# A macaron attention block on one core: the first pair's operands computed in place, one PV bank for both quads of a half, and the last PV chunk between the next half's first angle sets

**Profile.** The page is one execution under the profiler, slowest core; times in us unless marked ns, Lnnn a source line. Parts: engine busy times, 40 slices in busy tenths (PEclk is TensorE's granted clock), DMA queues, the critical chain, the costliest instruction groups (busy, mean ns, idle before and its releaser), DMA issues.

```text
span 3072.5 us, 30937 instructions
## 1 busy us (share of the span) xinstructions
PE 2121.9 (69%) x8193; PEld 1079.3 (35%) x8193; DVE 2751.3 (90%) x2412; ACT 2906.7 (95%) x2091; POOL 239.3 (8%) x347
## 2 busy tenths in 40 slices
PE   2767777766767766767766667776677766677764
PEld 2433334333334333334333334333334333333331
DVE  3799899899999999899999999989999999889785
ACT  1899999999999999999999999999999999999995
POOL 1010100101010000100101010000100101010000
PEclk9999899999999999899999999989999999989996
DMA  4555555444555445555444555445555444555320
GB/s 80 147 108 110 110 123 126 91 104 106 110 129 116 96 101 111 109 122 126 92 102 106 110 129 117 96 100 111 109 122 128 92 101 103 110 127 118 80 64 20
DMA packets 101193, 327.32 MB, mean 107 GB/s; under 512 B 37787, under 2 KB 38818, under 8 KB 78498
## 3 DMA queue, kind: packets, MB, share of 16 engines
q1 hardware_dynamic: 73410, 243.81, 33.2%
q0 software_dynamic: 27360, 82.66, 15.9%
q10 hardware_dynamic: 384, 0.39, 0.0%
HBM read 216.08 MB, written 103.55 MB: 104 GB/s over the span
## 4 chain that ended last, share of the span: by engine, by line
ACT 51%; issue 23%; DVE 15%; PE 6%; SPq 3%; ACTq 1%; DMA 0%; DVEq 0%; POOL 0%; POOLq 0%
ACT sins L995 37%; DVE acc L1334 14%; ACT acc L1002 12%; PE ps L688 4%; PE ps L680 2%; ACT L1002 1%; SPq L429 1%; SPq L384 1%; ACTq L993 1%; SPq L377 0%; ACT hc L1008 0%; SPq L417 0%; PE ps L616 0%; ACT wa L1015 0%; SPq L419 0%
## 5 line engine op out<-in xcount | busy, mean ns | idle before, releaser
L995 ACT ACTIVATE sins<-ps 128x1536 f32<-128x1536 f32 (+1 forms) x1728 | 2313.8, 1498 | 55.2 <-DVE acc L1334 29.5
L680 PE MATMUL ps<-qt,kt 128*128 128x512 f32 x5120 | 1655.2, 433 | 609.0 <-ACT sins L995 557.7
L1334 DVE SCALAR_TENSOR_TENSOR acc<-acc,ratio,sins 128x2048 f32<-128x2048 f32 x768 | 1753.3, 2348 | 0.0
L680 PEld LDWEIGHTS ps<-qt,kt 128*128 128x128 f32 x5120 | 841.4, 190 | 1324.2 <-ACT sins L995 1172.5
L1334 DVE SCALAR_TENSOR_TENSOR acc<-sins,ratio 128x2048 f32<-128x2048 f32 x256 | 591.6, 2343 | 62.5 <-ACT sins L995 62.5
L688 PE MATMUL ps<-acc,v_s 128*32 128x512 f32 x2048 | 324.2, 754 | 292.5 <-ACT acc L1002 290.7
L1002 ACT ACTIVATE acc<-acc,alpha_s 128x2048 f32<-128x2048 f32 x256 | 490.9, 1991 | 0.4
L688 PEld LDWEIGHTS ps<-acc,v_s 128*32 128x32 f32 x2048 | 55.7, 121 | 549.1 <-ACT acc L1002 429.5
L1216 DVE COPY o_sb<-ps 128x512 f32<-128x512 f32 x64 | 44.3, 692 | 132.4 <-ACT sins L995 98.1
L895 POOL DMA_DIRECT2D q_image<-q_hi x60 | 35.1, 584 | 1378.7 <-DMA kt<-k_image 1325.8
L898 POOL DMA_DIRECT2D k_image<-k_sp x180 | 100.7, 567 | 3.9 <-issue 3.9
(11 more groups left out here) (125 smaller groups left out, 734.8 us busy)
## 6 DMA issues: line engine op xcount, KB each, us to landing
qt<-q_image SPq DMA_DIRECT2D x504, 320.0 KB, 5.9
q_image<-q_hi POOLq DMA_DIRECT2D x60, 640.0 KB, 12.6
kt<-k_image SPq DMA_DIRECT2D x252, 128.0 KB, 6.8
k_image<-k_sp POOLq DMA_DIRECT2D x180, 128.0 KB, 15.8
q_image<-q_lo POOLq DMA_DIRECT2D x30, 640.0 KB, 13.1
oT_scratch<-o_sb SPq DMA_DIRECT2D x256, 16.0 KB
hc<-oT_scratch SPq DMA_DIRECT2D x16, 256.0 KB, 2.7
xc<-x_scratch SPq DMA_DIRECT2D x16, 256.0 KB, 2.8
```

Source lines behind the costliest of these rows:

```text
L680: mm = nc.tensor.matmul(ps[:, (s % SETS) * BANKS_SET + i, :], kt[:, slot, a, P * kb:P * (kb + 1)], qt[:, slot, f, :], start=True, stop=True)
L995: act.activation(ring[:, at:at + hi - lo, :], ps[:, bank:bank + hi - lo, :], ACT.Sin, scale=-TWO_PI_DOWN).then_inc(b_sin, 1)
L1334: ins = nc.vector.scalar_tensor_tensor(out=acc[:, unit, :], in0=before, scalar=ratio[:, h, f - 1:f], in1=sins[:, m % SINS, :], op0=ALU.mul ...
```

**Old kernel.**

| | before |
|---|---|
| median of 3 runs | 3071.57 us (3071.43 to 3076.71) |
| profiled execution, its own time | 3074.34 us |
| its span in the profile | 3072.5 us |
| mean granted TensorE clock | 0.931 |
| ScalarE (ACT) busy | 2906.7 us, 95% |
| VectorE (DVE) busy | 2751.3 us, 90% |
| TensorE matmul (PE) busy | 2121.9 us, 69% |
| sines on ScalarE, 1728 | 2313.8 us, 1498 ns each |
| additions on VectorE, 1024 | 2344.9 us, 2343 to 2348 ns each |

**Task.**

```python
x = x + 0.5 * ffn(layernorm(x))          # ffn: tanh(x @ W1 @ W2 @ W3 + bias)
x = x + attention(layernorm(x))          # x: (16, 512, 128), 16 heads of 8
x = x + 0.5 * ffn(layernorm(x))

def attention(x):
    q, k, v = (x @ W.T + b for each)     # (16, 16 heads, 512, 8)
    sim = q @ k.T / sqrt(8) / (abs(temperature) + 0.1)
    scores = sum over 5 frequencies of alpha[h, f] * sin(2 * pi * sim / freq[f] + phi[h, f])
    w = sigmoid(scores)
    w = w / (w.sum(-1) + 1e-10)
    return layernorm(w @ v @ Wo.T + bo) * gamma + beta
```

**Patch.** Row 0's first pair gets its `kt` and `qt` from projections with expanded weights, rounded and combined by VectorE in the place where the angle products read them, with no transfer; pair 1 is put together by transfers as before, its keys and the keys of the image by GpSimd. The loads of the weights are reordered, and work of row 0 is moved to later positions. PV of both quads of a half goes to one bank: the heads' values lie such that a quad's product fills half of each group of 32 rows, and one copy per half replaces two. The last of the eight chunks of a half's PV (four matmuls) is cut in two column halves, which follow angle sets 2 and 3 of the next half.

```diff
+            def first_keys(a):
+                side = slice(P // 2 * a, P // 2 * (a + 1))
+                nc.vector.scalar_tensor_tensor(out=kt[side, 0, a, :], in0=xk_x[side, :], scalar=cst[side, C_KALL:C_KALL + 1],
+                                               in1=rounded[side, NF, :], op0=ALU.mult, op1=ALU.subtract).then_inc(x_k, 1)
+            def first_queries(f):
+                round_first(f, xq_x, lo_x[:, f:f + 1])
+                dve.wait_ge(x_m, f + 2)
+                nc.vector.scalar_tensor_tensor(out=qt[:, 0, f, :], in0=xq_x, scalar=all_x[:, f:f + 1],
+                                               in1=rounded[:, f, :], op0=ALU.mult, op1=ALU.subtract).then_inc(x_q, 1)
+            dve.wait_ge(x_kps, 1)
+            nc.vector.tensor_scalar(xk_x, ps[:, BK_B, :], bqk_x[:, 1:2], None, ALU.add).then_inc(x_take, 1)
+            round_first(NF, xk_x, cst[:, C_KLO:C_KLO + 1])
+            first_keys(0)
+            nc.vector.tensor_scalar(xq_x, ps[:, BK_A, :], bqk_x[:, 0:1], None, ALU.add).then_inc(x_take, 1)
+            first_queries(0)
+            first_keys(1)
+            first_queries(1)
             take_keys(0, BK_B)
             take_queries(0)
+            first_queries(2)
             split(0, first=True)
+            first_queries(3)
+            first_queries(4)
             first_normalise(1, 1)
-            copy_values(0, 0, V_FIRST)
...
# SyncE: what is issued for row 0
-            first_pair_constants(0)
             first_pair_constants(1)
             sp.wait_ge(b_step, SPLIT_STEPS)
-            first_pair_queries(0)
             first_pair_queries(1)
-            write_image(0, 0)
-            write_image(0, 1)
+            for part in range(HALVES):
+                write_queries(0, part)
...
# TensorE
-            def attend(b, q, t):
-                bank = (BK_B, BK_A)[q % QPH]
+            def attend(half, q, t, cols=slice(0, L), ends=True):
                 for g in range(G):
-                    mm = nc.tensor.matmul(ps[R * g:R * (g + 1), bank, :], v_s[:, t, q * G + g, :],
-                                          acc[:, (q % QPH) * G + g, L * t:L * (t + 1)],
-                                          start=(t == 0), stop=(t == TC - 1))
+                    at = (half * UNITS + g * QPH) * R + RQ * q
+                    mm = nc.tensor.matmul(ps[R * g:R * (g + 1), BK_B, cols], v_flat[:, t, at:at + R],
+                                          acc[:, q * G + g, L * t + cols.start:L * t + cols.stop],
+                                          start=(q == 0 and t == 0), stop=(q == QPH - 1 and t == TC - 1 and ends))
...
                     for s in range(SETS, SETS_HALF):
                         angle_set(b, half, s)
+                        if s < SETS + 2 and not (first and half == 0):
+                            attend_last(1 - half, s - SETS)
...
-                    for t in range(TC):
-                        attend(b, QPH * half + 1, t)
+                    for t in range(TC if end else TC - 1):
+                        attend(half, 1, t)
...
# VectorE: one copy of PV per half
-            def copy_pv(b, q):
-                nc.vector.tensor_copy(o_sb[:, slot, :], ps[:, (BK_B, BK_A)[slot], :]).then_inc(b_o, 1)
+            def copy_pv(b, half):
+                dve.wait_ge(b_pv, b * NQ + QPH * (half + 1) + PV_CREDIT)
+                nc.vector.tensor_copy(o_sb[:, half, :], ps[:, BK_B, :]).then_inc(b_o, 1)
...
                 def second_half(m):
                     if m == 1:
-                        copy_pv(b, 1)
                         if not first:
                             normalise_x2(b)
+                        copy_pv(b, 0)
...
-                copy_pv(b, 0)
                 add_sines(b, 1, second_half)
...
-                copy_pv(b, 2)
...
# SyncE: ten stores follow a half's one copy, where five followed each quad's
+            def store_heads(i, half):
+                for q in range(QPH):
...
```

More of the change, by code:

```diff
@@ L14 @@
 R = P // G
+RQ = R // 2
 HALVES = 2
@@ L46, in constants @@
     c[0:2, C_BG], c[0:2, C_BB] = (-1, 1), (0, 1)
+    a, sign, part = np.arange(P) // (2 * R), np.arange(P) // R % 2, np.arange(P) // HD % (R // HD)
+    const, minus = part == 3, np.where(sign == 1, -1.0, 1.0)
+    for row in range(P):
+        if const[row]:
+            c[a[row], C_SELX + row] = r[row] < 2
+        else:
+            c[HD * a[row] + r[row], C_EXP + row] = 1.0
+    for to, of in ((C_PHIGX, C_PHIG), (C_PHIBX, C_PHIB), (C_MROWX, C_MROW)):
+        c[:, to] = np.where(const, c[:, of], 0)
+    c[:, C_QLO] = part == 1
+    c[:, C_QHL] = ~const
+    c[:, C_KLO] = np.where(part == 2, minus, 0)
+    c[:, C_KALL] = np.where(const, np.where(sign == 1, c[:, C_KC1], c[:, C_KC0]), minus)
+    c[:, C_ONE] = const
     return c
@@ L86, in build @@
         phi_s = sb("phi_s", [P, NF])
+        phi_gx = sb("phi_gx", [P, NF], F32R)
+        phi_x = sb("phi_x", [P, NF])
+        lo_x = sb("lo_x", [P, NF])
+        all_x = sb("all_x", [P, NF])
         ones = sb("ones", [P, P])
@@ L169, in build @@
         VH = D // HALVES
-        s_w = sem("weights_loaded")
+        s_ident = sem("identity_loaded")
+        s_cst = sem("other_constants_loaded")
+        s_w1, s_w2, s_w3 = (sem(f"ffn_weight_{n}_loaded") for n in (1, 2, 3))
+        s_wqk = sem("query_key_weights_loaded")
+        s_wvo = sem("value_output_weights_loaded")
+        s_bias = sem("bias_rows_loaded")
+        s_qkps = sem("query_key_weights_in_psum")
         s_const = sem("consts_loaded")
@@ L180, in build @@
         s_tab_step = sem("setup_table_step")
-        s_setup = sem("setup_done")
+        s_setup = sem("query_key_weights_copied")
+        s_brow = sem("bias_rows_split")
+        x_kps = sem("first_pair_keys_in_psum")
+        x_qps = sem("first_pair_queries_in_psum")
+        x_take = sem("first_pair_biased")
+        x_m = sem("first_pair_rounded")
+        x_k = sem("first_pair_keys_ready")
+        x_q = sem("first_pair_queries_ready")
         f_x = [sem(f"first_x_loaded_{r}") for r in range(FIRST)]
@@ L235, in build @@
         b_o = sem("b_pv_copied")
-        b_st = [sem(f"b_heads_stored_{slot}") for slot in range(QPH)]
+        b_st = [sem(f"b_heads_stored_{half}") for half in range(HALVES)]
         b_den = sem("b_denominators_loaded")
@@ L274, in by_token, with by_head, by_bank_row @@
             return ps[:, bank, :].rearrange("p (t d) -> p t d", t=TC)
+        def by_head(src, half):
+            return src[:, VH * half:VH * (half + 1)].rearrange("p (q g d) -> p q g d", q=QPH, g=G)
+        def by_bank_row(dst, half):
+            return dst[:, VH * half:VH * (half + 1)].rearrange("p (g q d) -> p q g d", g=G, q=QPH)
         block = ctx.enter_context(nc.Block())
@@ L297, in build @@
         PAIR_DMAS = 6
-        FIRST_DMAS = 32
+        FIRST_DMAS, FIRST_KEY_DMAS = 20, 12
+        KEY_STEPS = 6
+        QUERY_IMAGE, KEY_IMAGE = 3, 6
         LAST = B - 1
@@ L361, in _ @@
             sp.dma_start(bqk[:, 1:2], bk.rearrange("(p a) -> p a", a=1)).then_inc(s_const, 16)
+            for n, w in enumerate((Wv, Wo)):
+                sp.dma_start(wnat[:, 2 + n, :], w).then_inc(s_wvo, 16)
             sp.dma_start(xa[:, :, :], x[FIRST].rearrange("(p t) d -> p t d", t=TC)).then_inc(a_x, 16)
[L364 to L367, removed]
             def write_queries(n, part):
@@ L396, in load_pair @@
                 if pair % PAIRS_HALF == 0 and isinstance(n, int) and n == 0:
-                    sp.wait_ge(b_img0[pair // PAIRS_HALF], IMAGE_DMAS * 16)
+                    sp.wait_ge(b_img0[pair // PAIRS_HALF], QUERY_IMAGE * 16)
+                    sp.wait_ge(b_img0k[pair // PAIRS_HALF], KEY_IMAGE * 16)
                 elif pair % PAIRS_HALF == 0:
@@ L428, in first_pair_queries @@
                             to = P // 2 * a + R * c + HD * at
-                            sp.dma_start(qt[to:to + HD, pair, :, :].bitcast(F32).rearrange("r f l -> r (f l)"), src).then_inc(b_first[pair], 16)
+                            sp.dma_start(qt[to:to + HD, pair, :, :].bitcast(F32).rearrange("r f l -> r (f l)"), src).then_inc(b_first, 16)
             sp.wait_ge(s_ones, 5)
-            first_pair_constants(0)
+            sp.wait_ge(s_staged, 3)
             first_pair_constants(1)
+            sp.dma_start(q_d[:, 3 * HD:R].rearrange("h r f l -> h r (f l)"), q_const.rearrange("p f l -> p (f l)")).then_inc(b_cst, 16)
+            for c in range(2):
+                sp.dma_start(k_d[:, c, 3 * HD:R, :], k_const[:, c, :]).then_inc(b_cst, 16)
             sp.wait_ge(b_step, SPLIT_STEPS)
-            first_pair_queries(0)
             first_pair_queries(1)
@@ L438, in _ @@
                 sp.sem_inc(b_ld[slot], PAIR_DMAS * 16)
-            write_image(0, 0)
-            write_image(0, 1)
+            for part in range(HALVES):
+                write_queries(0, part)
             sp.wait_ge(b_cst, IMAGE_CONSTS * 16)
[L442 to L449, removed]
+            sp.wait_ge(b_img0[0], QUERY_IMAGE * 16)
```

(184 more changed lines are left out.)

218 lines of the change are left out of this document (110 added, 108 removed).

**Effect.** The edit saved 0.96% of the run time.

| | before | after |
|---|---|---|
| median | 3072.1 us (3071.43 to 3076.71, 4 runs) | 3042.97 us (3041.86 to 3046.48, 4 runs) |
| ratio, 95% interval | | 0.9904 [0.989, 0.9918] |
| span of the profiled execution | 3072.5 us | 3040.1 us |
| mean granted TensorE clock | 0.931 | 0.923 |

A forecast was written before the change was run, and what follows sets the result against it. The prediction took ScalarE to bound the kernel, busy 95% of the span. It summed 3071.6 - 41 (start) - 14 (between halves) + 2 (end) = 3018.6 us: predicted 3019 us, range 3004 to 3040.

The forecast's parts named there:

- The start: Row 0's first half: pair 0 computed in place lets the half's last addition end near 130 us instead of 171.6; 41 us gained.
- the first sine: Start of row 0 on ScalarE: with pair 0 computed in place, it runs near 30 us instead of 82.0 us.
- the first addition: VectorE in row 0: additions begin once split, other operands and ratios are made, near 48 us instead of 88.
- VectorE set the pace: Row 0 from near 80 us: VectorE's additions at 2.3 us each set the pace, the half's last ending near 130 us.
- What follows the first sine: Row 0: pair 1 needs 12 issues of 1.6 us after the split, near 60 us; image writes and pair 2's load near 80.
- Between halves: Boundaries between halves: moving the last PV chunk behind the next set removes nearly all ScalarE's angle-product wait; 14 us over 31 boundaries.
- The wait of 24.4 us behind VectorE: ScalarE's waits behind VectorE: the 24.4 us stay, since the saved copies are off its stretch of additions.
- The end: After the last copy: ten stores follow instead of five, which take 1.9 us; 2 us added.
- The way to slower: Each half's second sine: one bank's copy delays VectorE's first additions 2.5 us, 78 us in 31 halves, ending near 3110; slower 0.04.

**Why the prediction was wrong.**

**The start: forecast 41 us, measured 19 us.** This is the term that failed, and it is the whole miss; the step of it that failed is the first sine. The prediction held that computing pair 0's operands in place brings the first sine from 82 us to near 30 us. The operands are ready at 26.6 us, but the first sine runs at 63.3 us. The main cause of the measured outcome is that TensorE's first angle product waits on the semaphore of loaded pairs, `b_ld`, as every pair's does, and SyncE still gives that semaphore's first increment only behind the twelve transfers of pair 1's queries, at 60.3 us. The change took pair 0's wait for its transfers away and left the other wait on the same line of work. I counted operations and transfers and didn't follow each wait of the first product to the instruction that releases it. The trace of the kernel before had already named it:

```profile
78.96 2.90 PE L680 MATMUL ps<-qt,kt 128*128 128x512 f32 x6 [38.85 <-SPq L438]
```

Line 438 of that kernel is the same increment, behind all 24 query transfers, while the last of pair 0's own twelve was issued by 61.4 us. So the first product moved from 79.0 to 60.3 us for another reason than the prediction gave: twelve transfers fewer stand ahead of the increment, and the first of those left is issued at 38.1 us instead of 43.7. Moving the increment alone in the kernel before was not tried.

The late first sine is enough for the whole shortfall. The prediction had the first addition near 48 us and the half's last one done near 130 us, 82 us later. Measured were 69.9 us and 151.9 us, 82 us apart, with VectorE idle for 4.0 us of them: once it had sines, VectorE set the pace, as the prediction said. With the two increments moved ahead of pair 1's transfers and nothing else changed, the first sine ran at 29.3 us and the kernel took 3032.3 us, 11 us less; with them moved about 14 us later the kernel took 3055.4 us, 12 us more.

**What follows the first sine: forecast near 60 us for pair 1 and near 80 us for pair 2, measured with the early increment 65.9 and 92.6 us.** This step was too small as well, and the late increment hid it. With the increment early, the first addition came 26 us earlier, at 44.1 us, but the last one ended at 139.9 us, only 12 us earlier and not at 130. VectorE's waits for sines in that stretch of row 0, first with the whole change (26.3 us of them ahead of the first addition), then with the early increment, us in total, times, longest us:

```profile
DVE acc L1457 <- ACT sins L1075: 30.3, 5, 26.3
```

```profile
DVE acc L1457 <- ACT sins L1075: 15.0, 6, 4.1
```

These are 4.0 us against 15.0 us of idle time between the additions, and three additions beside GpSimd's work took 2.7 us more than elsewhere. The prediction counted pair 1 from the end of SyncE's issues; they ended at 60.5 us, and the queries landed 5 us later. The image of the first heads, which pair 2's load must wait for, landed at 76 us in each of the three kernels with the early increment, whether its writes were issued from 46 or from 61 us. Then the load took 16 us, among the writes of the other heads, and 9 us without them. With six of pair 1's transfers on another queue and the later heads' writes behind the load, the last addition ended at 132.3 us and the kernel took 3023.7 us, 5 us from the forecast. Why the first heads' writes take until 76 us was not settled: with the later heads' writes put off they landed no earlier. Two things stay untested: a kernel that cuts or splits these writes, and one without the writes of the key image, which GpSimd issued between 41 and 51 us, beside or shortly ahead of them.

**Between halves: forecast 14 us, measured 16 us.** Right, and for the stated reason: the last chunk of the products with the values (PV) had held up the angle products, and ScalarE's wait for them fell from 16.0 to 3.8 us in 28 halves, which is 13.5 us over 31 boundaries. With the last chunk put back ahead of the third angle set, and everything else of the change kept, it was 15.3 us and the kernel took 3059.1 us. The wait of 24.4 us behind VectorE stayed, as forecast. Where the last 2.5 of the 16 us come from wasn't looked into.

**The end: forecast 2 us more, measured 2.8 us.** Ten stores follow the last copy instead of five; the second group of four was slower (2.20 us against 1.31 us), which wasn't foreseen.

**The way to slower.** The prediction named one: with one bank, the copy at the second sine of each half would hold up VectorE's first additions by 2.5 us, 78 us in all. The copy does wait for the last chunk, but no addition was found late through it. The timeline of a boundary after the change:

```profile
1176.11 0.69 DVE L1339 COPY o_sb<-ps 128x512 f32<-128x512 f32 x1 [0.62 <-PE ps L750]
...
1177.15 2.35 DVE L1457 SCALAR_TENSOR_TENSOR acc<-sins,ratio 128x2048 f32<-128x2048 f32 x1 [0.35 <-ACT sins L1075]
```

The copy ends 0.35 us before the sine that the first addition waits for: it just fits. It is so at the other boundaries too. From 280 to 2800 us the additions waited for sines 55 times, about two for each half, and no wait of an addition for anything else is listed:

```profile
DVE acc L1457 <- ACT sins L1075: 17.8, 55, 0.4
```

**What to carry to other kernels.**

When a change removes one wait of an instruction, list all its waits and find for each the instruction that releases it and what stands ahead of that in its queue, in the trace of the kernel before too, where the bracket behind the waiting row names it; a credit that is given in program order behind slow issues is as late as they are. A gain at the start is worth its full size only up to the next thing that arrives on its own clock: here 34 us at the first sine gave 11 us of the kernel's time. A short product moved from the head of a boundary into the idle time between two sets gives back what the critical engine waited there, and no more, here 0.5 us each.

**What the runs showed of the hardware.**

While the queries' image was written, the DMA engines were busy for half of their time. The row of the whole change while they ran (PE busy, PEld, DVE, ACT, POOL, then the granted clock, the DMA share and GB/s):

```profile
70.00:75.00 5.00, 3.78 (x14) 2.06 (x13) 4.84 (x3) 5.00 (x5) 0.00 (x0) 1.00 0.52 212
```

Each of these writes covers eight heads of eight rows. The Trainium skill, "DMA: Bandwidth & Descriptors", section "Why a DMA increments its semaphore by 16 and not by 1", says that a transfer uses the largest number of engines, up to 16, that divides the slowest dimension of both sides. With eight heads that would be 8 of 16, an estimate by that rule, and the share of 0.52 agrees. Whether a split over 16 would land sooner was not tried.

Additions on VectorE, 2.34 us each elsewhere, were slower while GpSimd added two tensors. With the increments early, the two meet near 48 us:

```profile
L1457 DVE SCALAR_TENSOR_TENSOR acc<-sins,ratio x2: 2352/2852/3353, 44.1 to 46.3; 128x2048 f32<-128x2048 f32 x2
```

```profile
47.75 6.35 POOL L974 TENSOR_TENSOR acc<-acc,gb_bc 128x512 f32<-128x512 f32 x2
```

The columns of the first are minimum, median and maximum in ns. An addition took 3.35 us, and GpSimd's two operations 6.35 us, where they took 2.48 us with VectorE idle. The Trainium skill, "SBUF — State Buffer", section "SBUF: two separate sides", says that a VectorE operation with two SBUF inputs and a GpSimd operation that reads SBUF need the same port pair, which the one that starts first holds for its whole instruction while the other waits. That both engines were slowed here agrees with the shared pair. The order doesn't come out so: the addition of 3.35 us started at 46.3 us, 1.4 us ahead of GpSimd's first operation, and was still 1.0 us longer than elsewhere. The starts and spans on GpSimd are rough in this profile, so the order is less sure than the durations.
